# Attention over a graph on eight cores: two of eight key tiles of 40 units transposed by DMA, with regrouped opening loads and an interleaved last normalisation

**Profiler page.** The page is one execution under the profiler, slowest core; times in us unless marked ns, Lnnn a source line. Parts: engine busy times, 40 slices in busy tenths (PEclk is TensorE's granted clock), DMA queues, the critical chain, the costliest instruction groups (busy, mean ns, idle before and its releaser), DMA issues.

```text
span 211.4 us, 4189 instructions; the slowest of 8 cores (203.4 to 211.4 us)
## 1 busy us (share of the span) xinstructions
PE 199.6 (94%) x1582; PEld 152.9 (72%) x1582; DVE 141.2 (67%) x290; ACT 149.4 (71%) x278; POOL 61.1 (29%) x111
## 2 busy tenths in 40 slices
PE   8659999999999999999999999999999999999980
PEld 8446689796667677677767767777876867699970
DVE  0102385769899889879895974988687572161583
ACT  2102278889799898989998689999788893201462
POOL 1142717392920037004104000510830043512000
PEclk9965599999999999999999999999999999999998
DMA  5793879998899500000000000000199100000022
GB/s 98 127 251 88 200 145 183 208 219 237 203 177 318 203 3 0 3 0 0 3 0 3 2 2 3 0 0 3 12 325 418 41 3 0 3 0 0 2 102 99
DMA packets 9219, 19.47 MB, mean 92 GB/s; under 512 B 2192, under 2 KB 3664, under 8 KB 9072
## 3 DMA queue, kind: packets, MB, share of 16 engines
q0 software_dynamic: 3968, 10.16, 19.7%
q1 hardware_dynamic: 4368, 8.13, 14.2%
q10 hardware_dynamic: 864, 0.92, 1.9%
HBM read 12.52 MB, written 1.05 MB: 64 GB/s over the span
## 4 chain that ended last, share of the span: by engine, by line
PE 72%; ACT 13%; DVE 6%; DMA 5%; issue 1%; ACTq 1%; DVEq 0%
PE bank L876 22%; PE scores L889 12%; PE pv L864 12%; PE bank L795 7%; ACT ring L516 6%; PE bank L748 5%; DMA xT_sb<-xT_dram 5%; PE scores L898 4%; PE bank L760 3%; ACT probsT L501 3%; PE bank L775 2%; PE pv L748 2%; DVE ring L643 2%; ACT mask L460 1%; ACT probsT L505 1%; PE scores L834 1%
## 5 line engine op out<-in xcount | busy, mean ns | idle before, releaser
L643 DVE CUSTOM_DVE_ANT_0 ring<-scores,mask 128x1024 f32<-128x1024 f32 x64 | 77.2, 1212 | 3.5 <-PE scores L889 3.3
L876 PE MATMUL bank<-ident,ring 128*128 128x128 f32 x512 | 77.4, 277 | 0.4 <-ACT ring L516 0.2
L516 ACT ACTIVATE ring<-ring,low 128x1024 f32<-128x1024 f32 x64 | 73.6, 1150 | 3.9 <-DVE low L643 3.9
L876 PEld LDWEIGHTS bank<-ident,ring 128*128 128x128 f32 x512 | 59.7, 141 | 20.8 <-issue 12.6
L889 PE MATMUL scores<-k_stack,q_stack 128*128 128x512 f32 x128 | 60.0, 484 | 0.1
L501 ACT ACTIVATE probsT<-bank 128x512 f32<-128x512 f32 x64 | 38.1, 595 | 10.0 <-PE bank L876 8.2
L667 DVE COPY probsT<-bank 128x512 f32<-128x512 f32 x42 | 28.9, 688 | 11.7 <-PE bank L876 11.3
L864 PE MATMUL pv<-probsT,v_rows 128*32 128x256 f32 x512 | 34.1, 385 | 0.1
L889 PEld LDWEIGHTS scores<-k_stack,q_stack 128*128 128x128 f32 x128 | 24.4, 195 | 1.2 <-DVE low L643 0.5
L381 POOL TENSOR_TENSOR guard<-sums,recip 128x8 f32<-128x8 f32 x8 | 1.6, 205 | 75.7 <-DVE recip L676 75.7
L864 PEld LDWEIGHTS pv<-probsT,v_rows 128*32 128x32 f32 x512 | 13.7, 109 | 13.3 <-issue 7.3
(11 more groups left out here) (93 smaller groups left out, 223.7 us busy)
## 6 DMA issues: line engine op xcount, KB each, us to landing
q_stack<-adjT_dram POOLq DMA_DIRECT2D x4, 512.0 KB, 6.8
k_stack<-adjT_dram POOLq DMA_DIRECT2D x4, 512.0 KB, 10.0
mask<-adj_dram POOLq DMA_DIRECT2D x6, 256.0 KB, 7.2
k_stack<-k_parts SPq DMA_DIRECT2D x8, 128.0 KB, 3.9
k_stack<-k_parts POOLq DMA_DIRECT2D x8, 128.0 KB, 3.5
rows<-x_dram SPq DMA_DIRECT2D x1, 1024.0 KB, 10.0
xT_sb<-xT_dram SPq DMA_DIRECT2D x3, 256.0 KB, 6.5
q_stack<-parts POOLq DMA_DIRECT2D x8, 96.0 KB, 3.5
```

The lines of the kernel that those rows point to most:

```text
L516: act.activation(ring[:, e % RING, :], ring[:, e % RING, :], ACT.Exp, bias=low[:, e:e + 1], scale=-1.0, accum_out=sums[:, e // OCT % 2, e ...
L643: nc.vector.tensor_tensor_reduce(ring[:, e % RING, :], scores[:, e % 2, :], mask[:, query_tile(e), :], -SCALE, 3e38, ALU.add, ALU.min, low ...
L876: mm = nc.tensor.transpose(banks[bank][:, c * P:(c + 1) * P], ring[:, t % RING, k * P:(k + 1) * P], ident[:, :])
```

**Old kernel.**

| what | value |
|---|---|
| time before, median of 2 runs | 212.74 us (211.07 to 214.41) |
| the profiled execution, its own time | 213.48 us |
| its span on the profiled core (slowest of eight) | 211.4 us |
| spans of the eight cores | 203.4 to 211.4 us |
| TensorE (PE) busy | 199.6 us, 94% |
| ScalarE (ACT) busy | 149.4 us, 71% |
| VectorE (DVE) busy | 141.2 us, 67% |
| GpSimd (POOL) busy | 61.1 us, 29% |
| chain that ended last, by engine | PE 72%, ACT 13%, DVE 6%, DMA 5% |

**Task.**

```python
# x: (8, 1024, 256) float32, adj: (1024, 1024) int32, about 1.6% ones; 8 heads of 32
def _L0_gnn_ref(h, adj, Wq, bq, Wk, bk, Wv, bv, Wo, bo):
    q = split_heads(h @ Wq.T + bq)
    k = split_heads(h @ Wk.T + bk)
    v = split_heads(h @ Wv.T + bv)
    scores = jnp.einsum('bhqd,bhkd->bhqk', q, k) * scale
    scores = jnp.where((adj == 0)[None, None, :, :], -jnp.inf, scores)
    attn = jax.nn.softmax(scores, axis=-1)
    out = jnp.einsum('bhqk,bhkd->bhqd', attn, v)
    out = out.transpose(0, 2, 1, 3).reshape(b, n, D_MODEL)
    return out @ Wo.T + bo

def _L1_gnn_ref(x, adj, W, b):
    Wi, Wj = (W[:, :Din], W[:, Din:])
    mi = jnp.einsum('bkd,od->bko', x, Wi)
    mj = jnp.einsum('bkd,od->bko', x, Wj)
    deg = a.sum(axis=1)
    return deg[None, :, None] * (mi + b) + jnp.einsum('ij,bjo->bio', a, mj)

x = _layernorm(x + _L0_gnn_ref(...))
x = _layernorm(x + _L1_gnn_ref(...))
```

**Modification.** In units 16 to 55 TensorE transposes only key tiles 0 to 5, three to a bank, and the evictions copy 384 columns instead of 512. Key tiles 6 and 7 of the ring slot, seen as 512 16-bit columns, are transposed by one DMA transpose of SyncE per unit (128 KB) into a buffer of three places of four units each, laid over inputs that are no longer needed. A float32 column gives two 16-bit rows there, on neighbouring partitions. Four plain DMAs per four units bring the even and the odd partitions together on the same 128 partitions (keys in another order: those of both tiles mixed), and GpSimd interleaves the halves into `probsT`, two units per join. The values of tiles 6 and 7 are laid out in the same order of keys by eight small DMAs into `v_last`. VectorE's masking pass now waits, before it writes a ring slot, until the DMA transpose of the slot's former unit has landed. The loads of the edges move behind the last DMA transpose. At the opening, `wv` is loaded later, the second half of `wqk` waits for a quarter of `xT`, the loads of the first two adjacency tiles wait for less, and 60 warm-up matmuls replace 52. In the last normalisation the additions, statistics and square roots of neighbouring groups are interleaved, and VectorE normalises the last two tiles instead of the last one.

The diff, without blank lines and most of its context; not shown are the imports, the new semaphores, and the evictions, which take `turned_tiles(bank, t)` as their source:

```diff
@@ -33,11 +34,15 @@
 OCTETS = UNITS // OCT
-WARM_UPS = 52
+WARM_UPS = 60
 RING = 4
 PV_BATCH = 2
+XBAR_FROM, XBAR_END = 16, 56
+PE_TILES = NT - 2
+BEHIND = 4
+EDGE_STEP, JOIN_STEPS, VALUES_STEP, EDGES_STEP = 9, (9, 10), 18, 58
 BANKS = 3
@@ -199,10 +204,33 @@
+        v_last = [wv_sb[:, g, :].rearrange("p (k n) -> p k n", n=P) for g in range(G)]
+        crossed = [a.bitcast(U16).rearrange("p (u n) -> p u n", u=4) for a in (xT_sb[:, 0:2, :, :].rearrange("p q c n -> p (q c n)"), xT_sb[:, 2:4, :, :].rearrange("p q c n -> p (q c n)"),
+                                                                              wqk_sb[:, :, :, :, :].rearrange("p g k c n -> p (g k c n)"))]
+        paired = [k_parts1[:, i, :].bitcast(U16).rearrange("p (b u k n) -> p b u k n", b=2, u=4, k=2) for i in range(2)]
+        def half_tiles(t, half):
+            n = (PE_TILES if XBAR_FROM <= t < XBAR_END else NT) // 2
+            return range(half * n, (half + 1) * n)
-            o, unit, keys = t // OCT, t % OCT, slice(half * NT // 2, (half + 1) * NT // 2)
+            tiles = half_tiles(t, half)
+            o, unit, keys = t // OCT, t % OCT, slice(tiles[0], tiles[-1] + 1)
             return probsT[:, unit, keys, :] if o % 2 == 0 else probsT[:, keys, unit, :]
+        def turned_tiles(bank, t):
+            return banks[bank][:, 0:len(half_tiles(t, 0)) * P].rearrange("p (k n) -> p k n", n=P)
+        def crossed_place(t):
+            o, unit = t // OCT, t % OCT
+            tiles = probsT[:, unit:unit + 2, PE_TILES:NT, :] if o % 2 == 0 else probsT[:, PE_TILES:NT, unit:unit + 2, :]
+            return tiles.bitcast(U16)
...
@@ -264,6 +294,8 @@
                         eng.dma_start(dst[j * DH:(j + 1) * DH, 1, first:end].bitcast(F32), part[DH:2 * DH, first:end].bitcast(F32)).then_inc(landed, 16)
+                if i == 1 and not by_pool:
+                    eng.dma_start(wv_sb[:, :, :], wvT).then_inc(wv_in, 16)
@@ -321,7 +353,6 @@
             load(xT_sb[:, 3, :, :], xT[:, 3, :, :], xT_in[3])
-            load(wv_sb[:, :, :], wvT, wv_in)
@@ -334,11 +365,44 @@
+            def cross(t):
+                sp.wait_ge(probs_made, t + 1)
+                if t == XBAR_FROM:
+                    sp.wait_ge(v_made, len(V_PIECES))
+                    sp.wait_ge(q_made, len(Q_PIECES))
+                n, at = divmod(t - XBAR_FROM, 4)
+                if n >= 3 and at == 0:
+                    sp.wait_ge(paired_in[(n - 3) % 2], 64 * ((n - 3) // 2 + 1))
+                to = crossed[n % 3][:, at, :].rearrange("p (k n) -> p k n", n=P)
+                sp.dma_start_transpose(to, ring[:, t % RING, PE_TILES * P:N].bitcast(U16)).then_inc(crossed_in[t % RING], 16)
+            def bring_together(n, i):
+                b, a = divmod(i, 2)
+                if i == 0:
+                    for j in range(RING):
+                        sp.wait_ge(crossed_in[j], 16 * (n + 1))
+                    if n >= 2:
+                        sp.wait_ge(joined, 2 * (n - 1))
+                by_half = (xT_sb[b:P:2, 0:2, :, :], xT_sb[b:P:2, 2:4, :, :])[n % 3].rearrange("m q c n -> m (q c n)") if n % 3 < 2 else wqk_sb[b:P:2, :, :, :, :].rearrange("m g k c n -> m (g k c n)")
+                sp.dma_start(paired[n % 2][64 * a:64 * (a + 1), b, :, :, :].rearrange("p u k n -> p u (k n)"),
+                             by_half.bitcast(U16).rearrange("m (u a x) -> m u a x", u=4, a=2)[:, :, a, :]).then_inc(paired_in[n % 2], 16)
+            for t in range(XBAR_FROM, XBAR_END + BEHIND - 2):
+                if t < XBAR_END:
+                    cross(t)
+                n, at = divmod(t - BEHIND - XBAR_FROM, 4)
+                if n >= 0 and at < 2:
+                    for i in (2 * at, 2 * at + 1):
+                        bring_together(n, i)
             for first, end in LAST_GROUPS:
-                if end < NT:
+                if end < NT - 1:
                     sp.wait_ge(normed2, end)
                 else:
-                    sp.wait_ge(last_normed, 1)
+                    sp.wait_ge(last_normed, end - (NT - 2))
                 sp.dma_start(out[:, first:end, :], rows[:, first:end, :]).then_inc(out_sent, 16)
@@ -352,14 +416,14 @@
             pool.wait_ge(half_made, 1)
+            pool.wait_ge(ident_in_sem, 16)
+            pool.wait_ge(eye_made, 1)
+            for blocks in (eyes[:, 2 * DH:4 * DH], eyes[:, 7 * DH:11 * DH]):
+                twice = blocks.rearrange("p (b n) -> p b n", b=2)[:, :, 0:DH]
+                pool.tensor_copy(twice, ident[0:DH, 0:DH].unsqueeze(1).broadcast_to([DH, 2, DH])).then_inc(eye_made, 1)
             for t in range(2):
-                pool.wait_ge(xT_in[2 * t + 1], 16)
                 if t == 1:
-                    pool.wait_ge(ident_in_sem, 16)
-                    pool.wait_ge(eye_made, 1)
-                    for blocks in (eyes[:, 2 * DH:4 * DH], eyes[:, 7 * DH:11 * DH]):
-                        twice = blocks.rearrange("p (b n) -> p b n", b=2)[:, :, 0:DH]
-                        pool.tensor_copy(twice, ident[0:DH, 0:DH].unsqueeze(1).broadcast_to([DH, 2, DH])).then_inc(eye_made, 1)
+                    pool.wait_ge(xT_in[3], 16)
                 pool.dma_start(first_adj[t], adj[t * P:(t + 1) * P, :]).then_inc(adj_in[t], 16)
@@ -371,11 +435,17 @@
-            def guard_cols(o):
+            def know_edges(o):
                 pool.wait_ge(lowered, OCT * (o + 1))
+                if o > 1:
+                    pool.wait_ge(guard_made, o - 1)
                 pool.tensor_scalar(has_edge, low[:, OCT * o:OCT * (o + 1)], NO_EDGE, None, ALU.is_lt).then_inc(edge_known, 1)
+            def guard_cols(o):
+                has_edge = sums[:, o % 2, OCT:2 * OCT]
                 pool.wait_ge(recip_made, o + 1)
@@ -405,24 +475,56 @@
-            guard_cols(0)
-            guard_cols(1)
+            def join(t):
+                n, at = divmod(t - XBAR_FROM, 4)
+                pool.wait_ge(paired_in[n % 2], 64 * (n // 2 + 1))
+                pool.wait_ge(pv_made, t - OCT + 2)
+                to = crossed_place(t)
+                halves = paired[n % 2][:, :, at:at + 2, :, :]
+                if t // OCT % 2 == 0:
+                    pool.tensor_copy(to.rearrange("p u k (n b) -> p b u (k n)", b=2), halves.rearrange("p b u k n -> p b u (k n)")).then_inc(joined, 1)
+                else:
+                    for b in range(2):
+                        copy = pool.tensor_copy(to.rearrange("p k u (n b) -> p b u k n", b=2)[:, b], halves[:, b])
+                    copy.then_inc(joined, 1)
+            def order_values(n):
+                g, a, b = n // 4, n // 2 % 2, n % 2
+                pool.wait_ge(v_kept, len(V_PIECES))
+                pool.dma_start(v_last[g][64 * a:64 * (a + 1), b, :], v_rows[g][64 * b:64 * (b + 1), PE_TILES + a, :]).then_inc(v_last_in[g], 16)
+            for o in range(2):
+                know_edges(o)
+                guard_cols(o)
             pool.wait_ge(late_in, 3 * 16)
             pool.tensor_tensor(rows[:, :, :], rows[:, :, :], bo_sb[:, :].unsqueeze(1).broadcast_to([P, NT, D]), ALU.add).then_inc(x_biased, 1)
-            for p in range(PAIRS):
-                if p < PAIRS - 1:
-                    guard_cols(2 * p + 2)
-                scale_bias(p)
-                deviation(p)
-                if p < PAIRS - 1:
-                    guard_cols(2 * p + 3)
-                bias_x1(p)
-                if p == 1:
+            for u in range(VALUES_STEP, STEPS):
+                for s, work in ((EDGE_STEP, know_edges), (RECIP_STEP, guard_cols)):
+                    o, at = divmod(u - s, OCT)
+                    if at == 0 and 2 <= o < OCTETS:
+                        work(o)
+                for s, work in ((EPS_STEP - 1, scale_bias), (EPS_STEP + 1, deviation), (X1T_STEP + 1, bias_x1)):
+                    p, at = divmod(u - s, 2 * OCT)
+                    if at == 0 and 0 <= p < PAIRS - 1:
+                        work(p)
+                for j, s in enumerate(JOIN_STEPS):
+                    if XBAR_FROM <= u - s < XBAR_END and (u - s) % 4 == 0:
+                        join(u - s + 2 * j)
+                if 0 <= u - VALUES_STEP < 4 * G:
+                    order_values(u - VALUES_STEP)
+                if u == EDGES_STEP:
+                    pool.wait_ge(crossed_in[(XBAR_END - 1) % RING], 16 * (XBAR_END - XBAR_FROM) // RING)
                     for t in range(NT):
                         pool.dma_start(edges[t], adjT[t * P:(t + 1) * P, :]).then_inc(edges_in[t], 16)
+            for work in (scale_bias, deviation, bias_x1):
+                work(PAIRS - 1)
@@ -431,10 +533,10 @@
             act.dma_start(xT_sb[:, 2, :, :], xT[:, 2, :, :]).then_inc(xT_in[2], 16)
-            act.dma_start(wqk_sb[:, 1, :, :, :], wqk[:, 1, :, :, :]).then_inc(wqk_in[1], 16)
             act.activation(table_loader[:, :], warm_up[:, 0:1], ACT.Exp).then_inc(table_loaded, 1)
+            act.wait_ge(xT_in[1], 16)
+            act.dma_start(wqk_sb[:, 1, :, :, :], wqk[:, 1, :, :, :]).then_inc(wqk_in[1], 16)
```

(63 more changed lines are left out.)

**Predicted.** TensorE was taken to set the pace in the middle stretch, followed by ScalarE. Sum: 212.7 - 6.0 (transposes) - 0.9 (normalisation) + 0.7 (contention, late landings) = 206.5 us, range 202.0 to 214.5.

**Outcome.** The edit cost 2.2% of the run time.

The kernel became slower. Against executions of the kernel before on the same chips the ratio is 1.022, with a 95% interval of 1.013 to 1.032: some 4.7 us on 213.6 us. Whether the loss is over 2% the interval leaves open. The kernel before had 203.4 to 211.4 us on its eight cores.

What follows compares the result with a forecast made beforehand.

Steps and rivals of the forecast that it cites:

- What a spared transpose is worth on TensorE: TensorE, 40 crossed units: two of eight transposes fewer takes 0.22 us per unit off its chain, 8.8 us in all.
- I credit two thirds of the 8.8 us: 6 us: Crossed units: TensorE and ScalarE take turns on the chain, so only 6 us of TensorE's 8.8 us becomes time saved.
- A transpose of 128 KB should be near: SyncE's queue: a DMA transpose of 128 KB should land in about the 3.9 us of a plain copy.
- contention and late landings: Charge of 0.7 us added to the time for DMA contention and transposes that land late.
- About 6 us: VectorE's ring slots: room between the end of unit t's exponential and the write for unit t + 4, about 6 us.
- The strongest way to slower: 40 units: landings at 8+ us or queue above 2.2 us per unit; about 220 us; slower by over 2% 0.24.
- GpSimd's room of 3.2 us per join: GpSimd, middle stretch: two joins per four units fit into its free 24.8 of 34 us, up to 3.2 us each.
- The normalisation's 0.9 us: End of the kernel: interleaving the last normalisations saves about 0.9 us ahead of the last tiles' square root.
- The opening as neutral: Start of the kernel: the changed opening was taken to neither gain nor lose time.

**Why the prediction was wrong.**

It forecast 206.5 us, 3% faster; the change made the kernel 2.2% slower (ratio 1.022, interval 1.013 to 1.032), some 218 us by that ratio and above its range up to 214.5 us.

The main cause of the measured outcome is that DMA transposes came late at the start of the crossed units, and held the ring slots that VectorE has to overwrite; how many transposes TensorE is spared mattered less. The first ones (units 16 on) stand in SyncE's queue right behind 2 MB of input loads. They took 5.1 to 8.8 us to land (medians of the first three or four on four cores) instead of about 3. VectorE stood 2.2 to 6.4 us for the slot of unit 16, TensorE paused 1.1 to 5.3 us, and behind the longest pause its granted clock was 0.52 for 5 us. On three of the four cores units 23 and 24 landed late again (up to 5.8 us) and VectorE stood another 1.9 to 2.7 us. Units 16 to 27 so took 27.1 to 30.2 us, before 24.1 to 25.8 us. With the crossing begun at unit 24 instead of 16 the kernel was level with the one before (0.998, interval 0.986 to 1.009). With the crossing kept to units 24 to 47 it was at 0.996 (0.991 to 1.001), and 2 MB of needless loads put ahead of its first transpose brought the late landing back (9.8 us on one core), lengthened units 24 to 28 from 8 to between 10 and 13 us, and raised the ratio to 1.007 (1.002 to 1.013). So the loads ahead are shown to delay the first landings; the cause of the second late landing is not isolated.

The second place is the end, the time from the last masking on: it took 40.5 to 43.0 us, where the rest of the change alone, without the crossing, gave 39.4 or 39.5 us. The last gathers shared the DMA engines with 4 MB of edge loads, GpSimd stood in a join for 5.1 to 7.1 us, and TensorE waited 1.0 to 1.8 us on three of four cores for the reciprocals behind it in GpSimd's program (10.3 and 4.7 us on one core of a run that had the crossing with the old opening). With the edge loads moved behind the joins TensorE's wait for the reciprocals was gone on the four cores read, but on four of eight cores it then stood 1.1 to 1.7 us for the edges themselves; the ratio was 1.015 (1.001 to 1.029). How much of the loss the end carries is not proven by that.

Step by step:

- **What a spared transpose is worth on TensorE: right.** The prediction took 0.22 us per unit from the chain. Half a unit of transposes and scores went from 0.67 to 0.56 us.
- **"I credit two thirds of the 8.8 us: 6 us": mis-sized, the largest term.** In 24 units crossed without disturbance, 5.3 us of TensorE's work brought 1.1 us (from 55.5 to 54.4). In the changed kernel units 28 to 47 gained 0.8 to 1.5 us of 4.4, and only the last eight units, 48 to 55, gained 1.5 of 1.8 us. The prediction saw ScalarE as what TensorE would meet next. That was wrong: with a third of the columns in ScalarE's evictions the stretch stayed at 54.3 us, with VectorE's lightened 54.2, with both 53.4. That ScalarE was busy for over 90% of this stretch did not mean that its evictions held the pace; what does is not settled.
- **"A transpose of 128 KB should be near" the 3.9 us of a plain copy: right in a quiet queue, wrong where it counted.** From unit 24 on, with the crossing kept to units 24 to 47, transposes landed after 2.8 to 3.0 us (medians), plain copies of the same size after 3.2. The Trainium skill, "Advanced Engine Details and Errata", section "X-Bar Transpose (TRN2)", says that transpose DMAs are as fast as regular ones; these medians agree. The first ones, from unit 16 on, took 5.1 to 8.8 us (medians on four cores). The prediction read a typical landing from the page of the profile and never asked what else was in that queue at that moment; 0.7 us for "contention and late landings" stood where units 16 to 27 lost some 3 to 6 us.
- **"About 6 us" between the exponential of a unit and the write for the fourth unit behind it: wrong as a room for the landing alone.** The time that a transpose stands in SyncE's queue before it is issued was put at nothing. With the crossing kept to units 24 to 47, one of them stood there 2.3 us behind gathers and landed 3.0 us after its issue, and VectorE waited 1.3 us for it, although the queue held nothing but the crossing's own transfers.
- **The strongest way to slower was named, with the wrong extent.** It asked for 8 us from issue to landing and a slow ring in all 40 units, 220 us. The mechanism, VectorE held at a ring slot by a late landing, is the one that came, but on the first units and not all along, and together with a loss at the end that it did not name. That the time lies near 220 us is in part luck.
- **GpSimd's room of 3.2 us per join: right as a sum, wrong as a test.** A join took 1.35 to 1.5 us. What cost time was its place: a join that waits for its gather holds back the reciprocals behind it.
- **The normalisation's 0.9 us: near, then given back.** With the rest of the change and no crossing, the time from the last masking to the end went from 40.3 to 39.4 or 39.5 us. With the crossing it was 40.5 to 43.0 us.
- **The opening as neutral: right.** The rest of the change without the crossing gave 1.005 (0.997 to 1.013), and the crossing with the old opening was no faster (1.043, interval 1.030 to 1.057).
- **The clock was not in the sum.** The pauses of 5.3 and 4.7 us were paid again behind them, at 0.52 for 5 us and at 0.66 over a window of 10 us. The slowest of eight cores sets the time, so one late landing on one core is enough.

**What to carry to other kernels.**

Before work moves to an idle DMA queue, look at what that queue and the DMA engines carry at its first and its last use, not only in the middle: the two largest losses here lay at the start and behind the end of the crossed units, and beginning one octet later was enough to bring the kernel level. Add the time a transfer stands in an in-order queue to the time it takes to land. Do not credit work taken from the busiest engine in full before a run shows it: here 24 undisturbed units gave back 1.1 of 5.3 us, and a run that lightens the supposed next limit costs little and shows whether it is one. And put nothing urgent behind a wait for a transfer in an in-order program, as the reciprocals stood here behind the last joins.

**What the runs showed that was not expected.**

- A pause of TensorE can cost more than its length: after 5.3 us without matmuls came 5.0 us at a granted clock of 0.52. In the run with the old opening the 10 us window at the end of and behind a pause of 4.7 us had 0.66. Length alone does not tell: on core 7 of the changed kernel the 4 us behind a pause of 1.76 us had full clock, and those behind one of 1.73 us had 0.57.
- Crossing keeps the DMA engines 0.57 to 0.61 busy at only 108 to 112 GB/s; the page of the changed kernel's profile counts 24,720 packets under 512 B against 2,192 before. That is some 184 GB/s for a share of 1 (112 / 0.61); the window with the edge loads moved 324 GB/s at 1.31, or 247 GB/s for a share of 1.
- A pause can be regained in part: behind the made delay, units 28 to 48 ran in 44.4 to 45.4 us where they otherwise took 45.7 to 47.1.
